# Second layer's experts: Silu on ScalarE in one pass, the next batch's rows copied by VectorE, the values' products in the third expert's turn

### What is the reference?

```python
qkv = x @ W_qkv + b_qkv
scores = jnp.einsum('bhqd,bhkd->bhqk', q, k) / np.sqrt(D)
attn = jax.nn.softmax(scores, axis=-1)
out = jnp.einsum('bhqk,bhkd->bhqd', attn, v)
...
h1 = jnp.einsum('td,eid->tei', x2, w1)
h3 = jnp.einsum('td,eid->tei', x2, w3)
h = jax.nn.silu(h1) * h3
y = jnp.einsum('tei,edi,te->td', h, w2, cw)
z = jax.nn.silu(x2 @ sw1.T) * (x2 @ sw3.T) @ sw2.T
```

### What does the change do?

The second experts' nonlinearity becomes one ScalarE instruction, `Silu`, from PSUM; VectorE's pass `sl` goes, and its remaining pass is a plain product. `Exp`, `Tanh` (of the gate) and `Silu` now alternate on ScalarE, and after a batch's last `Silu` an `Exp` of one column is issued whose result is not used. The three copies of the next batch's transposed rows (`xqT`) move from ScalarE, where they stood after the fifth group of exponentials, to VectorE, after the choice of experts; the transposes themselves move one group up. The two items "values" move from the first expert's turn to the start of the third's, and the numbers of items in each expert's turn change with them.

```diff
-    items = heads + [("values", half) for half in range(2)] + attended
-    items += scores(16) + [("rows_T", 0)] + scores(1) + [("rows_T", 1)] + scores(5)
+    items = heads + attended + [("values", half) for half in range(2)]
+    items += scores(14) + [("rows_T", 0)] + scores(1) + [("rows_T", 1)] + scores(5)
...
-    items += scores(13) + [("maxima", 1)] + scores(8)
+    items += scores(17) + [("maxima", 1)] + scores(6)
...
-ITEM_TURNS = {True: [6, 4, 8, 8, 8, 8, 8, 8, 8], False: [4, 4, 0, 0, 4, 4, 4, 0, 0]}
-PIECES = {0: [0, 0, 0, 0, 0], 3: [1, 1, 1, 0, 0], 4: [1, 1, 0, 1, 1], 6: [1, 1, 1, 1, 2], 8: [1, 1, 2, 2, 2]}
+ITEM_TURNS = {True: [4, 4, 8, 8, 8, 8, 8, 9, 9], False: [4, 4, 0, 0, 4, 4, 4, 0, 0]}
+PIECES = {0: [0, 0, 0, 0, 0], 3: [1, 1, 1, 0, 0], 4: [1, 1, 0, 1, 1], 8: [1, 1, 2, 2, 2], 9: [1, 2, 2, 2, 2]}
...
-SPLIT_BEFORE_SUM = (3, 5, 8)
+SPLIT_BEFORE_SUM = (3, 6, 8)
...
             def tanh_expert(b, e):
                 act.wait_ge(fp1.sem, fp1.at(b, e + 1))
                 if e >= 3:
-                    act.wait_ge(fsilu.sem, fsilu.at(b, e - 2))
-                act.activation(th[:, e % 3, :], psW[:, e % 2, :], ACT.Tanh, scale=0.5).then_inc(ftanh.sem, 1)
+                    act.wait_ge(fhid.sem, fhid.at(b, e - 2))
+                act.activation(th[:, e % 3, :], psW[:, e % 2, :], ACT.Silu).then_inc(fsilu.sem, 1)
+                if e == E:
+                    act.activation(table_of_exp[:], gate_b_sb[:, 0:1], ACT.Exp)
...
-                    if i == 4 and following:
-                        for k in range(KT):
-                            copy_split(n3, b + 1, k, xqT, FRONT_BANKS[k])
...
+            def copy_front(b):
+
+                dve.wait_ge(n3.tr.sem, n3.tr.at(b, 1))
+                dve.tensor_copy(xqT[:, 0, :], FRONT_BANKS[0]).then_inc(n3.T.sem, 1)
+                dve.wait_ge(n3.tr.sem, n3.tr.at(b, 2))
+                for half in range(2):
+                    dve.tensor_copy(xqT[half * KR:(half + 1) * KR, 1, :], FRONT_BANKS[1][KM - KR:KM, :]).then_inc(n3.T.sem, 1)
...
-            def silu_expert(b, e):
-                dve.wait_ge(ftanh.sem, ftanh.at(b, e + 1))
-                if e >= 1:
-                    dve.wait_ge(fhid.sem, fhid.at(b, e))
-                dve.scalar_tensor_tensor(out=sl[:], in0=th[:, e % 3, :], scalar=1.0, in1=psW[:, e % 2, :],
-                                         op0=ALU.add, op1=ALU.mult).then_inc(fsilu.sem, 1)
...
-                dve.scalar_tensor_tensor(out=hid[e % 2][:], in0=sl[:], scalar=0.5, in1=psW[:, 2, :],
-                                         op0=ALU.mult, op1=ALU.mult).then_inc(fhid.sem, 1)
+                dve.tensor_tensor(hid[e % 2][:], th[:, e % 3, :], psW[:, 2, :], ALU.mult).then_inc(fhid.sem, 1)
...
                 if not first:
                     choose_experts(b + -1, cw[1 - par])
+                if following:
+                    copy_front(b + 1)
...
-                    if i == 4 and following:
+                    if i == 3 and following:
                         front_transposes(b + 1)
```

More of the change, by code:

```diff
@@ L329, in tower @@
         th = sb("th", [P, 3, T])
-        sl = sb("sl", [P, T])
+        table_of_exp = sb("table_of_exp", [P, 1])
         hid = [sb(f"hid{i}", [P, T]) for i in range(2)]
@@ L460, in tower @@
         fp = sig("fp", E + 1)
-        ftanh = sig("ftanh", E + 1)
         fsilu = sig("fsilu", E + 1)
@@ L1162, in _ @@
             act.wait_ge(dve_set3.sem, DVE_SETS3)
-            for k in range(KT):
-                copy_split(n3, 0, k, xqT, FRONT_BANKS[k])
             def copy_maxima(b, g, bank):
@@ L1647, in batch @@
                     if not first:
-                        silu_expert(b + -1, e)
                         gate_expert(b + -1, e)
@@ L1694, in _ @@
             enter(0, 0)
+            copy_front(0)
             for which in range(2):
@@ L1703, in _ @@
             for e in range(E + 1):
-                silu_expert(NB - 1, e)
                 gate_expert(NB - 1, e)
```

### What did one profiled run look like?

How to read it: one execution, slowest core, us unless ns; L and a number is a source line. 1 busy time by engine, 2 the same in 40 slices (tenths; PEclk the granted TensorE clock), 3 DMA queues, 4 the chain that set the end, 5 groups by cost and what they waited for, 6 DMA issues and landing times.

```text
span 6711.7 us, 115066 instructions
## 1 busy us (share of the span) xinstructions
PE 5850.8 (87%) x40310; PEld 4551.9 (68%) x40311; DVE 5178.7 (77%) x5126; ACT 4895.1 (73%) x9266; POOL 4504.2 (67%) x2936
## 2 busy tenths in 40 slices
PE   6889899898898998988989989839968888888888
PEld 5788788887888888888888888826623434343434
DVE  4888998998999989989899898912256666676764
ACT  5999899898998998999989989903324444544444
POOL 4999999999999999999999999912202222222223
PEclk9999999999999999999999999969978999999999
DMA  1111121121111111112112122131122212223120
GB/s 52 67 70 71 68 73 65 66 73 63 71 71 65 75 62 71 73 63 71 66 70 74 62 71 71 68 95 37 36 54 41 51 40 47 53 35 58 32 55 8
DMA packets 174288, 405.30 MB, mean 60 GB/s; under 512 B 18304, under 2 KB 133248, under 8 KB 140944
## 3 DMA queue, kind: packets, MB, share of 16 engines
q1 hardware_dynamic: 163920, 377.74, 18.7%
q0 software_dynamic: 9792, 20.10, 1.0%
HBM read 348.56 MB, written 49.22 MB: 59 GB/s over the span
## 4 chain that ended last, share of the span: by engine, by line
POOL 43%; PE 22%; issue 18%; DVE 7%; DMA 4%; ACT 3%; SPq 1%; POOLq 0%; DVEq 0%; ACTq 0%
POOL state L832 39%; PE psW L2126 3%; PE psW L1945 3%; POOL b_diag L836 2%; DMA ks<-parts_dram 2%; DVE neg_max L1587 2%; DMA parts_dram<-parts 2%; PE psW L2130 2%; ACT pT L1214 2%; PE psY L1955 1%; PE psW L2141 1%; PE psB L2152 1%; POOL x_sorted L845 1%; PE psC L2152 1%; DVE state L1321 1%
## 5 line engine op out<-in xcount | busy, mean ns | idle before, releaser
L832 POOL TENSOR_TENSOR state<-state,c_ring 128x1024 f32<-128x1024 f32 x1536 | 3653.7, 2402 | 290.6 <-DVE state L1321 287.5
L1321 DVE TENSOR_TENSOR_SCAN state<-decay,psD 128x1024 f32<-128x1024 f32 x1536 | 3417.6, 2271 | 326.3 <-PE psD L1744 199.1
L1002 ACT ACTIVATE decay<-dt,a_neg 128x511 f32<-128x511 f32 x3072 | 2037.1, 712 | 312.1 <-DVE state L1321 310.5
L1743 PE MATMUL psD<-ident,dT 128*128 128x128 f32 x9216 | 1571.9, 281 | 337.4 <-DVE state L1321 326.1
L1013 ACT ACTIVATE dT<-uT,bT 128x384 f32<-128x384 f32 x3072 | 1706.0, 605 | 0.0
L1753 PE MATMUL psYT<-ident,state 128*128 128x128 f32 x12288 | 1630.4, 277 | 59.1 <-POOL state L832 41.1
L1753 PEld LDWEIGHTS psYT<-ident,state 128*128 128x128 f32 x12288 | 1415.5, 143 | 89.3 <-POOL state L832 78.4
L1743 PEld LDWEIGHTS psD<-ident,dT 128*128 128x128 f32 x9216 | 1110.0, 144 | 515.0 <-DVE state L1321 413.2
L1744 PE MATMUL psD<-b_diag,uT 128*128 128x128 f32 x6144 | 1212.9, 280 | 0.0
L1744 PEld LDWEIGHTS psD<-b_diag,uT 128*128 128x128 f32 x6144 | 952.6, 196 | 0.0
L788 POOL TENSOR_TENSOR rstd<-vare,neg_half 128x4 f32<-128x4 f32 x32 | 32.6, 1018 | 820.1 <-DVE vare L1307 820.1
(11 more groups left out here) (324 smaller groups left out, 7055.1 us busy)
## 6 DMA issues: line engine op xcount, KB each, us to landing
c_ring<-c_dram SPq DMA_DIRECT2D x256, 1024.0 KB, 4.7
parts_dram<-parts SPq DMA_DIRECT2D x32, 576.0 KB, 5.7
qs<-parts_dram SPq DMA_DIRECT2D x96, 192.0 KB, 6.0
ks<-parts_dram SPq DMA_DIRECT2D x96, 192.0 KB, 6.3
xt_in<-x_sorted SPq DMA_DIRECT2D x72, 96.5 KB, 1.9
h_in<-h_dram SPq DMA_DIRECT2D x17, 384.0 KB, 3.4
y_in<-y_tok SPq DMA_DIRECT2D x17, 384.0 KB, 4.1
w_sb<-w SPq DMA_DIRECT2D x4, 1536.0 KB, 19.8
```

Source lines behind the costliest of these rows:

```text
L832: pool.tensor_tensor(state[v % STATES][:], state[v % STATES][:], by, ALU.mult).then_inc(weighed.sem, 1)
L1002: last = act.activation(decay[v % DECAYS][:, j, 1:T], dt[par][:, m, 1:T], ACT.Exp, scale=a_neg[:, m, n:n + 1])
L1321: dve.tensor_tensor_scan(flat(state[v % STATES]), flat(decay[v % DECAYS]), flat(psD[v % 2]), 0.0, ALU.mult, ALU.add).then_inc(scanned.sem, 1)
L1743: pe.transpose(psD[v % 2][:, j, c * P:(c + 1) * P], dT[n % DRIVES][:, c, m * P:(m + 1) * P], ident[:])
```

### What were the times without the change?

| | |
|---|---|
| time, median of 3 runs | 6718.81 us (6717.53 to 6724.35) |
| profiled execution: time, span | 6713.62 us, 6711.7 us |
| busy, share of the span | TensorE 87%, VectorE 77%, ScalarE 73%, GpSimd 67% |
| granted TensorE clock, mean | 0.963 |
| exponentials `pT<-psW` (L1214) | 768 of 608 ns |
| row maxima `neg_max` (L1587) | 768, 684 to 685 ns each |
| tanh of the experts (L1205) | 144 of 597 ns |

### What was expected?

Bound: second layer's chain, ScalarE-TensorE exponentials, HBM trip, then the experts' TensorE-VectorE loop. 1.8 + 3.9 + 0.5 - 0.6 = 5.6 us a batch, 84 us over 15, tail 1 or 2: 6718.8 - 85, about 6634 us; 6590 to 6682 us 8 times in 10.

### Faster or slower?

Faster: a run takes 1.2% less time than it did.

The changed kernel took 6638.15 us (median of 4 runs, 6634.49 to 6641.02) against 6720.83 us of the kernel before (4 runs): a ratio of 0.9877, 95% interval 0.9861 to 0.9892, or 82.7 us less. The profiled execution took 6641.02 us, its span is 6639.2 us. Within the second layer more was gained than that. It begins with the first cast `y_b<-y_in`, whose first and last start stand in the tile's row.

The account below looks back on a forecast made before the run.

Parts of the forecast that it names:

- The main cause: Experts' part, TensorE-VectorE loop: VectorE's pass `sl` leaves the chain, 0.60 us in six and a half turns, 3.9 us a batch.
- Second table load: Load for the unused Exp, ahead of the last two experts' weighted results: 1.283 us, of which perhaps 0.6 us shows.
- the gate's Tanh: ScalarE, experts' part: may add two more table loads if it shares no table with Silu; expected to share one.
- the load ahead of the first Silu: ScalarE, one added table load a batch, 1.283 us, expected to be hidden by the trip through HBM.
- the trip through HBM: Split parts' transfer after a batch's first part: doesn't change, hides `sl` in the first two experts and one table load.
- Copies: Next batch's row copies leave ScalarE's queue on the chain, about 1.8 us a batch, and should be hidden on VectorE.
- Values: Values' products moved: third expert's products precede the keys' wait, heads' transposes lose their filler; only 0.5 us a batch counted.
- The wait for the keys: TensorE idles 1.30 us until the keys land; moving the values' products lets the third expert's products come before it.
- a wait for the heads: TensorE: the heads' transposes lose the values' products as filler, so only 0.5 us a batch is counted for the move.

### Why was the prediction right, and which terms were off?

The forecast was 6634 us, 85 us less than before, and the kernel took 6638.15 us, 82.7 us less; repeated on another occasion it took 6626.06 us, 92.7 us less.

**The main cause** is the pass that VectorE no longer makes, and it was named rightly: the pass for (tanh + 1) x stood in the loop between TensorE and VectorE, ahead of the row maxima that free the banks for the next score blocks. With this part of the change alone (one Silu on ScalarE for the tanh and the pass) the second layer lost 60.0 to 66.7 us, against 1792.8 and 1799.5 us in two profiles of the kernel before, of the 88 to 92 us that the whole change took from it, and one expert's turn with eight items fell from 7.22 to 6.51 us, another from 7.31 to 6.51 us. Leaving the pass out without any Silu, so without table loads, gave 58.5 to 65.2 us, the same. The term was counted as 0.60 us in six and a half turns, 3.9 us a batch; measured were at least 0.71 us in six turns, 4.3 us, since after the remaining pass the next row maximum now starts 0.59 us later instead of 0.69 us.

**Second table load: mis-sized.** The forecast let 0.6 us a batch show of the load for the Exp whose result is not used. The mean batch with Silu alone is 102.44 us and without the pass and the loads 102.32 us, so some 0.1 us, by batches that scatter over more than 1 us. In the changed kernel ScalarE still idles 0.65 us for TensorE after this load, in each of 13 batches. That the gate's Tanh needs no load of its own, and that the load ahead of the first Silu hides, was right: there are 16 loads ahead of a Silu, 16 ahead of the unused Exp and none at the Tanh. The load ahead of the Silu follows the last exponentials, and ScalarE waits another 3.48 us after it; what ends that wait is the first expert's product, and not the trip through HBM, behind which the forecast had put the load.

The Trainium skill, page "ScalarE activation tables: per-element evaluation and per-set limits", section "What a function is on this engine", says that with the same operands every function costs the same and that a change of set is one load. The trace agrees, with 597 ns for the Tanh of 128x512 before and 597 ns for the Silu after. The Trainium skill's page "ScalarE: Activation LUTs", section "What ACT_TABLE_LOAD costs", gives about 2.66 us for a switch, 1.28 us of load and a drain. Here the Silu ends at 5394.94 us, the load runs from 5394.95 us for 1.28 us, and the Exp starts at 5396.25 us: 1.31 us in all, with no room for a drain. The measurement decides.

**Copies: mis-sized.** The copies of the next batch's transposed rows were to come off the chain with their whole 1.8 us a batch. VectorE did them beside the chain, as forecast, but the transposes ahead of them, of which half had run beneath the copies, came onto the chain whole: ScalarE waits 1.25 us in the group of exponentials behind them, 0.33 us in one without them. With the copies moved alone the mean batch fell by 0.7 to 1.2 us, a batch at the full granted clock by 1.2 to 1.4 us, and the time by 11.4 us.

**Values: the mechanism right, the size not resolved.** For the new place of the values' products 0.5 us a batch was counted. Moved alone they gave 0.3 to 0.9 us of the mean batch and 0.1 to 0.3 us at the full granted clock, and the time did not change clear of noise (ratio 0.9986 to 1.0005). The wait for the keys was read as 1.30 us in one batch; from the third batch on it is 0.6 to 2.6 us. As forecast, it went and a wait for the heads came: 1.61 us when moved alone, 0.90 us in the changed kernel, 0.71 us less. The forecast that the trip through HBM goes on hiding the first two experts' passes held with Silu alone, but not in the changed kernel, where no transfer ends the wait for the first score block from the third batch on, and the first expert's remaining pass stands on the chain ahead of the heads' division. So the removed pass shortens that wait too, and the values may be worth more beside it than alone; no run isolates this.

**Sum.** Between batches at the full granted clock the parts made alone gave 4.2 to 4.5 us (Silu with its loads), 1.2 to 1.4 us (copies) and 0.1 to 0.3 us (values), 5.5 to 6.2 us in all, against the two profiles of before; the whole change gave 6.1 to 6.3 us (106.1 and 106.3 us before, 99.96 us after), so at most 0.6 us is left for what the parts do together. The forecast had 5.6 us. That it came so near is in part luck: the pass with its load was counted 0.9 to 1.2 us too low, the copies 0.4 to 0.6 us and the values 0.2 to 0.4 us too high, and these errors mostly cancelled. The time showed 82.7 us at first and 92.7 us in the repeat. The changed kernel's executions had a mean granted clock of 0.957 or 0.958 at first and of 0.960 or 0.961 in the repeat, beside executions of the kernel before at 0.959 to 0.962; so the repeat is the fairer comparison, and the second layer's own loss of 88 to 92 us agrees with it.

### What carries over to other kernels?

A pass that an in-order engine makes ahead of the work which frees another engine's buffers cost its full length here each time it stood in that loop (0.71 us a turn); another engine may take it over even with table loads, if the loads fall where that engine waits anyway. When a copy moves off the chain, look at what had run beneath it, as that comes to light. And when a change acts in one stage of a long program, measure the stage by its own start and end in the trace, and compare stretches of the same granted clock, as the other stages and the clock may wander by more than a small part is worth.

### What did the runs show of the hardware that was not expected?

The unchanged first part, 4912.2 to 4932.0 us in eight profiles, wanders by 0.4%. It goes with the time for which TensorE's granted clock was at 1.2 GHz in it, 364 us in the shortest and 405 us in the longest. In the scan stage from 460 to 4200 us GpSimd's largest group was idle for 225.6 us behind VectorE's scan in the first profile of before, 237.2 us in its second and 245.7 us in the changed kernel. Whether the lower clock makes the waits or the waits the lower clock is open.

The cast of `y_b`, with which VectorE begins a batch, takes 549 ns in most batches of the kernel before and 1135 ns in the changed one, and 1138 ns with Silu alone. In the batch looked at, GpSimd's sum of expert results runs from 5397.77 us for 1.81 us, across the start of the cast at 5398.86 us; before, it had ended at 5399.42 us, ahead of the cast at 5399.78 us. With the pass left out and Tanh kept, the sum overlaps the cast by 0.38 us instead of 0.72 us, and the cast takes 793 ns; in both kernels it ends 0.42 us after the sum. That GpSimd's sum holds up the cast is read from these times, and it wasn't isolated; the batch doesn't wait for this cast, as the transposes that need it come some 10 us later.
